# The last step of a two-layer block: down product split around transposes, ReLU parts on one engine, norm per token tile

### What does this kernel compute?

```
x = LN(x + attn_block(x))                      # 16 sequences of 512 tokens, D = 256
    # attn_block: linear attention, residual, then an MLP: x + gelu(LN(x) @ w1 + b1) @ w2 + b2
h = relu(x @ Wq1.T + b1)                       # Wq1, Wq2: ternary weights, d_ff = 1024
x = LN(x + h @ Wq2.T + b2)                     # the last norm is the output
```

### What does the change do?

In the step before the last, the ternary down product is issued for three token tiles, then come the last step's transposes (now token tile by token tile, each waiting for its own normalised tile), then the fourth token tile. VectorE's split of the transposed input moves into that step, between its two output halves. In the last step VectorE makes all eight low parts, and GpSimd goes straight to the bias addition after the previous step's scales. The last norm works per token tile: `bn_stats`, one `bn_aggr`, one addition of epsilon, the power on GpSimd for one column, and the scaling on VectorE alone. Its results go to buffers of their own (`last_zs` in `x1`, `last_os` in `x_in`) and leave in four stores in place of two.

```diff
@@ gpsimd
-                if back and not front:
-                    for m in range(0, M, 2):
-                        pool.wait_ge(uh_done, M * i + m + 1)
-                        nc.gpsimd.tensor_tensor(uT[1][:, m], u_sb[:, m],
-                                                uT[0][:, m].bitcast(F32), ALU.subtract).then_inc(ul_done, 1)
...
+            for t in range(T):
+                pool.wait_ge(last_levels, 3 * t + 3)
+                nc.gpsimd.tensor_tensor(last_rstd[:, t:t + 1], last_veps[:, t:t + 1], half4[:, t:t + 1],
                                         ALU.pow).then_inc(last_scaled, 1)
@@ vector
+                    dve.wait_ge(uh_done, M * i + m + 1)
+                    nc.vector.tensor_tensor(uT[1][:, m], u_sb[:, m], uT[0][:, m].bitcast(F32),
+                                            ALU.subtract).then_inc(ul_done, 1)
                 if front:
                     mlp_output(i + 1, ahead)
...
+                if front:
+                    ffn_output(i, 0)
+                    if not ahead:
+                        split(S - 1, x2h_done, x2l_done, x2T)
+                    ffn_output(i, 1)
                     aggregate(LN_Z, i)
+                else:
+                    for t in range(T):
+                        last_output(t)
+                        if t:
+                            last_normalise(t - 1)
+                    last_normalise(T - 1)
...
+                nc.vector.bn_stats(last_bn[:, t], last_zs[:, t]).then_inc(last_levels, 1)
+                dve.wait_ge(last_levels, 3 * t + 1)
+                nc.vector.bn_aggr(last_mv[:, t], last_bn[:, t]).then_inc(last_levels, 1)
+                dve.wait_ge(last_levels, 3 * t + 2)
+                nc.vector.tensor_scalar(last_veps[:, t:t + 1], last_mv[:, t, 1:2], LN_EPS, None,
+                                        ALU.add).then_inc(last_levels, 1)
+
+            def last_normalise(t):
+                dve.wait_ge(last_scaled, t + 1)
+                nc.vector.tensor_scalar(last_os[:, t], last_zs[:, t], last_mv[:, t, 0:1], last_rstd[:, t:t + 1],
+                                        ALU.subtract, ALU.mult).then_inc(last_out, 1)
@@ tensor
+            def last_transposes():
+                for t in range(T):
+                    pe.wait_ge(x2_done, T * (S - 1) + t + 1)
+                    for c in range(C):
+                        mm = nc.tensor.transpose(pT[:, c, t * P:(t + 1) * P], x2[:, t, c * P:(c + 1) * P], ident[:])
+                mm.then_inc(x2Tp, 2)
...
+                if ahead:
                     ffn_down(i)
                 else:
+                    ffn_down(i, range(T - 1))
+                    last_transposes()
+                    ffn_down(i, range(T - 1, T))
@@ sync
+            for t in range(T):
+                sp.wait_ge(last_out, t + 1)
+                sp.dma_start(rows_of(out_rows, S - 1)[:, t * D:(t + 1) * D], last_os[:, t]).then_inc(s_out, 16)
```

More of the change, by code:

```diff
@@ L79, in build @@
         half4 = sb(whole, "half4", [P, T])
+        last_bn = sb(whole, "last_bn", [P, T, 6])
+        last_mv = sb(whole, "last_mv", [P, T, 2])
+        last_veps = sb(whole, "last_veps", [P, T])
+        last_rstd = sb(whole, "last_rstd", [P, T])
         minus1 = sb(whole, "minus1", [P, 1])
@@ L154, in build @@
             o_sb = sb(ph, "o_sb", [P, T, D])
+            last_zs = x1
+            last_os = x_in
         pT = whole.enter_context(nc.psum_tensor("pT", [P, C, N], F32))
@@ L191, in build @@
         (x1Tp, x1h_done, x1l_done, h_mm, g_done, hh_done, hl_done, r_done, w2_mm, r2_done, x2Tp, x2h_done,
-         x2l_done, u_mm, u_done, uh_done, ul_done, ul_odd, x2b_done, f_mm, z_done,
-         last_mm, last_z, last_levels, last_moments_done, last_scaled, last_even, last_odd) = sem(
+         x2l_done, u_mm, u_done, uh_done, ul_done, x2b_done, f_mm, z_done,
+         last_mm, last_z, last_levels, last_scaled, last_out) = sem(
             "x1Tp", "x1h_done", "x1l_done", "h_mm", "g_done", "hh_done", "hl_done", "r_done", "w2_mm", "r2_done",
-            "x2Tp", "x2h_done", "x2l_done", "u_mm", "u_done", "uh_done", "ul_done", "ul_odd", "x2b_done", "f_mm",
+            "x2Tp", "x2h_done", "x2l_done", "u_mm", "u_done", "uh_done", "ul_done", "x2b_done", "f_mm",
             "z_done",
-            "last_mm", "last_z", "last_levels", "last_moments_done", "last_scaled", "last_even", "last_odd")
+            "last_mm", "last_z", "last_levels", "last_scaled", "last_out")
         passes3 = [(0, 0), (0, 1), (1, 0)]
@@ L206, in last_bank @@
             return pO[:, t, 0:D] if t < 2 else pT[:, t - 2, 0:D]
-        def last_low(m):
-            return (ul_odd, m // 2 + 1) if m % 2 else (ul_done, M * (S - 1) + m // 2 + 1)
         def rows_of(dram, j):
@@ L324, in _ @@
             mlp_step(S - 1, False)
[L325 to L330, removed]
+            for t in range(T):
+                sp.wait_ge(last_out, t + 1)
+                sp.dma_start(rows_of(out_rows, S - 1)[:, t * D:(t + 1) * D], last_os[:, t]).then_inc(s_out, 16)
+            sp.wait_ge(s_out, 16 * (S + 3))
         @block.gpsimd
@@ L422, in _ @@
             mlp_step(S - 1, True, False, False)
[L424 to L428, removed]
+            for t in range(T):
+                pool.wait_ge(last_levels, 3 * t + 3)
+                nc.gpsimd.tensor_tensor(last_rstd[:, t:t + 1], last_veps[:, t:t + 1], half4[:, t:t + 1],
                                         ALU.pow).then_inc(last_scaled, 1)
-                pool.wait_ge(last_scaled, 2 * h + 1)
-                nc.gpsimd.tensor_tensor(nmr[LN_Z][:, part], nmean[LN_Z][:, part], rstd[LN_Z][:, part],
-                                        ALU.mult).then_inc(last_scaled, 1)
         @block.scalar
@@ L625, in _ @@
             mlp_step(S - 1, False, False)
[L627 to L632, removed]
         @block.vector
@@ L910, in mlp_step @@
                         gelu_low(i + 1, m)
-                split(i, x2h_done, x2l_done, x2T)
-                if front:
+                    split(i, x2h_done, x2l_done, x2T)
                     for m in range(HEAD - 1, M):
                         gelu_low(i + 1, m)
-                else:
-                    aggregate(LN_Z, i - 1)
                 if ahead:
@@ L922, in mlp_step @@
                     nc.vector.tensor_copy(uT[0][:, m], u_sb[:, m]).then_inc(uh_done, 1)
[L923 to L930, removed]
+                    dve.wait_ge(uh_done, M * i + m + 1)
+                    nc.vector.tensor_tensor(uT[1][:, m], u_sb[:, m], uT[0][:, m].bitcast(F32),
+                                            ALU.subtract).then_inc(ul_done, 1)
                 if front:
                     mlp_output(i + 1, ahead)
[L933 to L941, removed]
-                    aggregate(LN_Z, i)
+                if front:
[3 more added lines that the diff above has]
+                    ffn_output(i, 1)
+                    aggregate(LN_Z, i)
+                else:
[4 more added lines that the diff above has]
+                    last_normalise(T - 1)
             def ffn_output(i, h):
@@ L959, in last_output @@
                     dve.wait_ge(x2b_done, S)
-                    dve.wait_ge(out_done, T * (S - 1))
                 dve.wait_ge(last_mm, t + 1)
-                nc.vector.tensor_tensor(z_sb[:, t], last_bank(t), x2b[:, t], ALU.add).then_inc(last_z, 1)
+                nc.vector.tensor_tensor(last_zs[:, t], last_bank(t), x2b[:, t], ALU.add).then_inc(last_z, 1)
                 dve.wait_ge(last_z, t + 1)
[L964 to L984, removed]
@@ L1001, in _ @@
             mlp_step(S - 1, False, False)
[L1003 to L1008, removed]
         @block.tensor
@@ L1196, in product, with ffn_down @@
                                         start=a == 0 and m == 0, stop=a == 1 and m == M - 1)
[L1198 to L1202, removed]
+            def ffn_down(i, tiles=range(T)):
+                if tiles[0] == 0:
+                    pe.wait_ge(uh_done, M * (i + 1))
+                    pe.wait_ge(ul_done, M * (i + 1))
+                for t in tiles:
                     if t % 2 == 0:
@@ L1209, in ffn_down @@
                         mm.then_inc(f_mm, 1)
+            def last_transposes():
[4 more added lines that the diff above has]
+                mm.then_inc(x2Tp, 2)
             def last_ffn_down():
                 pe.wait_ge(z_done, 2 * (S - 1))
+                pe.wait_ge(x2l_done, 2 * S)
                 for m in range(M):
@@ L1221, in last_ffn_down @@
                             if t == 0:
-                                pe.wait_ge(*last_low(m))
+                                pe.wait_ge(ul_done, M * (S - 1) + m + 1)
                             mm = product(last_bank(t), t, a, m)
@@ L1231, in mlp_step @@
                         mlp_up(i + 1, m)
-                pe.wait_ge(x2_done, T * (i + 1))
-                transposes(x2, x2Tp)
                 if front:
+                    pe.wait_ge(x2_done, T * (i + 1))
+                    transposes(x2, x2Tp)
```

(11 more changed lines are left out.)

### What does the profiler show before the change?

One profiled execution on the slowest core, in us unless ns is written; L12 is line 12 of the kernel. 1 busy time (PEld: TensorE's weight loads), 2 busy tenths in 40 slices (PEclk: granted clock), 3 DMA queues, 4 the chain that ended last, 5 costly groups with the idle time before them and its releaser, 6 DMA issues.

```text
span 924.5 us, 16927 instructions
## 1 busy us (share of the span) xinstructions
PE 903.6 (98%) x5870; PEld 822.6 (89%) x5870; DVE 648.7 (70%) x1599; ACT 538.2 (58%) x963; POOL 267.3 (29%) x255
## 2 busy tenths in 40 slices
PE   6999999999999999999999999999999999999996
PEld 4898989989889898989989899898999989899895
DVE  6878878879897476674766757667575765747656
ACT  4666656565556647384573846648375474755723
POOL 3234221312230414224043240423404133141304
PEclk9999999999999999999999999999999999999998
DMA  8221121111201100111011010110101101011001
GB/s 284 70 76 62 46 91 45 68 69 46 103 36 53 62 24 24 49 43 46 23 45 45 23 68 23 45 45 23 68 23 45 45 23 68 23 45 45 1 23 46
DMA packets 15871, 48.40 MB, mean 52 GB/s; under 512 B 1632, under 2 KB 4576, under 8 KB 15840
## 3 DMA queue, kind: packets, MB, share of 16 engines
q1 hardware_dynamic: 15424, 47.20, 14.3%
q10 hardware_dynamic: 416, 0.80, 0.2%
HBM read 31.21 MB, written 16.78 MB: 52 GB/s over the span
## 4 chain that ended last, share of the span: by engine, by line
PE 94%; DVE 4%; ACT 1%; DMA 1%; issue 0%; POOL 0%; ACTq 0%; POOLq 0%
PE pH L1024 34%; PE pO L1024 23%; PE pO L1195 13%; PE pH L1175 12%; PE pT L1016 6%; PE pO L1063 3%; PE pT L1088 2%; PE pH L1088 2%; DVE kf L677 1%; DMA qkv_raw<-qkv_w_dram 1%; DVE uT_l L929 0%; PE pT L1195 0%; DVE fq L782 0%; DVE k L672 0%; PE pO L1119 0%; DVE uT_h L922 0%
## 5 line engine op out<-in xcount | busy, mean ns | idle before, releaser
L244 POOL TENSOR_TENSOR rstd<-veps,half 128x4 f32<-128x4 f32 x63 | 69.2, 1098 | 615.7 <-DVE veps L237 615.7
L883 DVE TENSOR_TENSOR hT_l<-pH,hT_h 128x512 fp32r<-128x512 f32 x128 | 88.4, 691 | 69.1 <-ACT hT_h L564 69.1
L559 ACT ACTIVATE pH<-pH,b1c 128x512 f32<-128x512 f32 x128 | 84.7, 662 | 59.9 <-PE pH L1024 52.5
L450 ACT ACTIVATE x<-r,nmr,rstd 128x256 f32<-128x256 f32 x64 | 33.3, 591 | 137.3 <-POOL nmr L246 137.3
L597 ACT ACTIVATE u_sb<-pH,cols 128x512 f32<-128x512 f32 x128 | 86.9, 690 | 22.6 <-PE pH L1175 22.6
L925 DVE TENSOR_TENSOR uT_l<-u_sb,uT_h 128x512 fp32r<-128x512 f32 x120 | 83.1, 692 | 4.1
L1024 PE MATMUL pH<-x1T_h,w_h 128*128 128x512 f32 x256 | 80.6, 396 | 0.0
L1175 PE MATMUL pH<-x2T_h,fq 128*128 128x512 f32 x256 | 78.6, 390 | 1.2 <-ACT x2T_h L444 0.7
L564 ACT ACTIVATE hT_h<-pH 128x512 fp32r<-128x512 f32 x128 | 77.1, 603 | 3.5
L1024 PE MATMUL pH<-x1T_h,w_l 128*128 128x512 f32 x256 | 79.0, 390 | 0.0
L1024 PE MATMUL pH<-x1T_l,w_h 128*128 128x512 f32 x256 | 78.9, 390 | 0.0
(11 more groups left out here) (149 smaller groups left out, 1986.8 us busy)
## 6 DMA issues: line engine op xcount, KB each, us to landing
src_sb<-src_dram SPq DMA_DIRECT2D x16, 512.0 KB, 3.3
x_dram<-x_sb SPq DMA_DIRECT2D x16, 512.0 KB, 2.6
x_in<-x_dram SPq DMA_DIRECT2D x16, 512.0 KB, 3.3
r_sb<-src_dram SPq DMA_DIRECT2D x16, 512.0 KB, 3.3
out_dram<-o_sb SPq DMA_DIRECT2D x15, 512.0 KB, 2.7
w_raw<-w_dram SPq DMA_DIRECT2D x2, 1024.0 KB, 8.8
f_raw<-fw_dram SPq DMA_DIRECT2D x2, 1024.0 KB, 8.4
qkv_raw<-qkv_w_dram ACTq DMA_DIRECT2D x1, 768.0 KB, 6.3
```

The costliest lines, as they stand in the source:

```text
L244: nc.gpsimd.tensor_tensor(rstd[n][:], veps[n][:], half4[:], ALU.pow).then_inc(scale_done[n], 1)
L450: nc.scalar.activation(result[:, t], source[:, t], ACT.Identity, bias=nmr[n][:, t:t + 1], scale=rstd[n][:, t:t + 1]).then_inc(norm_done[n], 1)
L559: nc.scalar.activation(pH[:, m % 4], pH[:, m % 4], ACT.Gelu, bias=b1c[:, m:m + 1]).then_inc(g_done, 1)
L883: nc.vector.tensor_tensor(hT[1][:, m], pH[:, m % 4], hT[0][:, m].bitcast(F32), ALU.subtract).then_inc(hl_done, 1)
```

### What were the times without the change?

| | |
|---|---|
| median of 3 runs | 927.29 us (927.08 to 927.52) |
| profiled execution | 926.54 us, span 924.5 us |
| TensorE busy | 903.6 us, 98% of the span |
| VectorE busy | 648.7 us, 70% |
| ScalarE busy | 538.2 us, 58% |
| GpSimd busy | 267.3 us, 29% |
| granted TensorE clock, mean | 0.996 |

### Faster or slower?

The edit hardly moved the run time (+0.25%).

The changed kernel takes 929.34 us (median of 8 runs, 928.26 to 930.45), the kernel before 927.06 us beside it (8 runs). The ratio is 1.0025, 95% interval 1.0015 to 1.0034: slower, by about 2.3 us. The profiled execution took 928.48 us, its span is 926.4 us.

A forecast was written before the change was run, and what follows sets the result against it. Near the end VectorE's high and low ReLU parts, then TensorE's last down product, then a serial normalisation bound the kernel. Product end 0.6 us later, tail about 1.2 us shorter, net -0.6 us: 926.6 us, range 923.7 to 928.2.

The forecast's parts named there:

- The bias addition in VectorE's way: Last step: GpSimd's bias addition starts near 902.2 us inside VectorE's chain of casts and subtractions, adding 2.3 us.
- The earlier start: Around tile 3's 1.9 us down product: next product and first cast, near 901.65 us, start about 0.85 us sooner.
- The clock: Last 50 short products on TensorE: 6.0 us, plus 1.3 us for granted clock 0.50 after the sparse stretch.
- The shorter norm: Tail from last sum to last normalised tile: about 2.5 us for 3.54; with smaller stores saves about 1.2 us.
- The sum of the end: Rewritten end of the kernel: product ends 0.6 us later, tail saves about 1.2 us, net -0.6 us.
- The rival named in the prediction: Last step: bias addition does not hold VectorE up; 924.8 us, or 923.2 if clock stays up; clearly faster had chance 0.34.

### Why was the prediction wrong?

The prediction was 926.6 us, 0.7 us under the 927.29 us of the kernel before, in a range of 923.7 to 928.2 us, and most likely no change beyond 0.2%; measured were 929.34 us against 927.06, a slowdown of 0.25%.

**The step that failed: no term for the first 889 us.** The sum held only what the rewritten end does (a net -0.6 us; 927.29 - 0.6 is 926.7, a tenth above the 926.6 stated), and took it for granted that code whose instructions do not change keeps its time. It does not. Four new tiles, declared ahead of the activations, move those by 192 bytes, and in the first 889 us, the body, TensorE's products run at other rates: 233 ns for 227 with 512 columns, 118 ns for 120 with 256. That is 2.64 us up to the point at which the changed instructions begin, and it is the main cause of the outcome. Two runs show it from both sides. The old kernel with an unused 192-byte tile in the same place and no other edit took 929.28 us against 927.26 and reached that point at 892.55 us, the changed kernel at 892.53. The changed kernel with the same four tiles declared last took 927.13 us and reached it at 889.95 us, the old kernel at 889.89. Why the products' rate follows the tiles' addresses stays open.

**The bias addition in VectorE's way: right.** It was forecast that GpSimd's bias addition, no longer behind four subtractions, would start inside VectorE's chain of casts and subtractions and hold it up by 2.3 us. One subtraction took 2.77 us in place of 0.69, a delay of 2.08 us. With the addition moved ahead of the chain, into another tile, all subtractions of the chain took 0.69 us and the kernel took 923.79 us, against 927.13 without that move. The Trainium skill, "SBUF — State Buffer", section "SBUF: two separate sides", says that VectorE and GpSimd share one pair of ports: a GpSimd operation, or a VectorE operation with two inputs in SBUF against a GpSimd one that reads SBUF, whichever starts first, holds the pair for its whole length, and the other is fully blocked. The trace agrees: the subtraction began 0.36 us after GpSimd's addition and ended 0.55 us after the addition's end, most of the 0.69 us that it needs alone.

**The earlier start: right.** Transposes and casts around the fourth token tile's product were to bring the next product forward by 0.85 us and the first cast to 901.65 us. That cast started at 904.05 us, 901.41 us without the 2.64 us of the body, against 902.50 us before.

**The clock: near enough in the profiled execution.** 6.0 us were forecast for the last 50 products and 1.3 us more for TensorE at half clock, with the last product's end at 919.1 us. Its sum came at 921.79 us, 919.15 us without the body's 2.64. That it fits so closely is luck: the last high part was ready at 914.00 us, 911.36 us without the body's 2.64, where 911.8 us was forecast, and the products then took 7.8 us for 7.3. How long the clock stays down differs between executions, though. Four of the changed kernel's eight runs, with a mean granted clock of 0.997, took 928.3 to 928.7 us, the other four, at 0.995 to 0.996, 930.0 to 930.5 us. That spread alone does not carry the time out of the range: without the 2.64 us the two groups would have taken 925.6 to 926.0 and 927.4 to 927.8 us, inside the 923.7 to 928.2 us of the prediction.

**The shorter norm: right.** From the last sum to the last normalised tile 2.5 us were forecast and 2.46 us measured (3.54 us before). From there to the end of the span it is 926.4 - 924.25 = 2.15 us for 2.44 us before. The tail saved 1.4 us where 1.2 were forecast.

**The sum of the end: right in one execution, not borne out over many.** The end, from 889 us on, went from 34.6 to 33.9 us in the profiled executions, -0.7 us for the forecast -0.6. Over many runs that gain is not to be seen. With the tiles at the addresses of before the new end gave a ratio of 1.0008 (0.9998 to 1.0018) to the old kernel, where -0.6 us would be 0.9994, outside that interval; with the tiles 192 bytes further on the new end took 929.34 us and the old one 929.28. In the profile with the addresses of before the dense products had 4.7 us at half clock, which costs an estimated 2.4 us (half of that time), where 1.3 us were set aside. That such longer spells use up the gain in all runs is likely (the mean granted clock has a median of 0.995 there and of 0.996 in the old kernel), but not shown.

The rival named in the prediction, a VectorE that is not held up by the bias addition, is what the kernel with the addition moved ahead shows, with the tiles at the addresses of before: 923.79 us, inside the 923.2 to 924.8 us that were given for it. By the forecast's own terms the last product would there end at 919.1 - 2.3 = 916.8 us, not at the 917.2 given, and the time be 923.1 to 924.4 us; its sum came at 917.0 us, and 923.79 us lies inside that too.

### What carries over to other kernels?

A kernel bound by TensorE can change its time all over when a declaration is added, here by 2.0 to 4.7 us of 927: compare the start of the first instruction that a change touches before judging the change itself, and if that has moved, put new small tiles after the others, or try the old kernel with an unused tile of the same size. Work on GpSimd that is brought forward can land in a chain of VectorE operations and hold it up, here by 2.1 us; place it where the trace shows VectorE idle or not held up (here beside two subtractions that read one operand from the memory of TensorE's products and took 1.29 us with or without it), and into a free tile if the old one is still read. Effects of one or two microseconds at the end need several runs, since the spell of half clock after a sparse stretch of TensorE differs in length from run to run.

### What did the runs show of the hardware that was not expected?

The rate of back-to-back products depends on where the tiles lie in on-chip memory, by 2 to 3%, at full granted clock. With the activations at the addresses of before 32 products of 512 columns took 7.25 us and 96 of 256 columns 11.51 us; moved by 192 bytes 7.46 and 11.31 us; moved by 128 bytes 7.45 and 11.52 us in the last step, while in the step before it 48 of the latter kind took 5.76 us and the next 48 took 5.70 us. In the products of 512 columns the moved tile is what streams through the array, in those of 256 it is the loaded one and the weights that stream kept their place. Which property of the address counts is open; the place within 128 bytes, kept by the move of 128, is not enough to tell. Tiles of the other engines moved along, so that it is the products' own operands that count is likely but not shown. No other moves were tried.

The granted clock fell to 0.50, the lower of its two levels (1.2 and 2.4 GHz), after similar sparse stretches, but not at the same point of the program: after VectorE's last low part had been started in the changed kernel (914.9 us there), and more than 2 us before it in the same kernel with the tiles declared last (909.4 us). The spell lasted 3.4 us in one and some 6.8 us in the other.
